# A gated delta-rule block with its values stored negated, two first-chunk copies on ScalarE, and another order of stages

## The edit

Negated values, first copies on ScalarE, another order.

The values `vt` are stored with a factor of -1 by the ScalarE copy that moves them out of PSUM. The product `y` of the first chunk reads `vt` directly, so the VectorE instruction that wrote -v to `res` for that chunk is gone, and the three other residuals add `vt` where they subtracted it. The copy of the first update into the state `st`, and that of the first chunk's output into `xo`, are made by ScalarE instead of VectorE. `res_ready` counts three steps for a head instead of four. The lists START, ORDER and TAIL are replaced as a whole; their old and new contents are cut here to the first and last lines of ORDER. The pieces of the ternary quantization (`beside`) can now hang on stages of START and TAIL too.

```diff
@@ -85,39 +85,39 @@
-    at(-1, ("intra_mm", 0), ("out", 0)) + at(0, ("p", 0), ("p_mm", 0)) + at(1, ("split_low", 1), ("silu", K), ("project", Q))
-    + at(-1, ("ks_mm", 1)) + at(0, ("vt", 1), ("t_mm", 0)) + at(-2, ("x_low", g1)) + at(3, ("load_raw", 0))
...
-    + at(0, ("state", 0), ("y_copy", 1), ("update_mm", 0)) + at(2, ("conv", K, 1)) + at(1, ("t_copy", 1), ("u_copy", 1))
-    + at(-1, ("o_turn", g1)) + at(0, ("load_wout", 0))
+    at(-1, ("y", 2)) + at(0, ("p_mm", 3)) + at(1, ("turn", K)) + at(0, ("p", 3)) + at(1, ("conv", Q, 3)) + at(0, ("silu", V1))
+    + at(1, ("silu", K)) + at(0, ("kw", 0)) + at(1, ("project", V0)) + at(0, ("t_mm", 3)) + at(2, ("split_low", 0))
...
+    + at(-1, ("o_rnorm", g1)) + at(2, ("conv", Q, 2)) + at(-1, ("o_norm", g1)) + at(0, ("q_part", 1))
+    + at(1, ("u_copy", 0), ("u_mm", 2), ("low", g0)) + at(0, ("y_copy", 1), ("qs_mm", 2))
@@ -292,14 +293,18 @@
     for q, a in enumerate(TERNARY_AT):
         beside.update(quantize(q, a))
     apart = {*START, *TAIL}
-    out = list(START)
+    out = []
+    for event in START:
+        out += [event, *beside.get(event, [])]
     for s in range(-FAR, NK - NEAR):
         for offset, stage, *n in ORDER:
             event = (stage, s + offset, *n)
             if 0 <= s + offset < NK and event not in apart:
                 out.append(event)
                 out += beside.get(event, [])
-    return out + list(TAIL)
+    for event in TAIL:
+        out += [event, *beside.get(event, [])]
+    return out
 
 
 SCHEDULE = schedule()
@@ -526,7 +531,7 @@
         low_ready, resid_mm, resid_ready, fix_mm, inv_ready = (
             signal(n, 2) for n in ("low_ready", "resid_mm", "resid_ready", "fix_mm", "inv_ready"))
         ks_mm, qs_mm, res_ready, y_mm, y_ready, upd_mm, intra_mm, qe_ready, st_ready, o_ready = (
-            signal(*n) for n in (("ks_mm", 3), ("qs_mm", 3), ("res_ready", 4), ("y_mm", 4), ("y_ready", 4), ("upd_mm", 3),
+            signal(*n) for n in (("ks_mm", 3), ("qs_mm", 3), ("res_ready", 3), ("y_mm", 4), ("y_ready", 4), ("upd_mm", 3),
                                  ("intra_mm", 4), ("qe_ready", 3), ("st_ready", 3), ("o_ready", 4)))
         gated, o_squares, o_eps, o_rnorm, o_normed, o_turn_mm, xt_ready, xt_low, out_mm, added = (
             signal(n, 2) for n in ("gated", "o_squares", "o_eps", "o_rnorm", "o_normed", "o_turn_mm", "xt_ready", "xt_low",
@@ -800,12 +805,15 @@
 
             def y(b, n):
 
-                pe.wait_ge(res_ready.sem, res_ready.at(b, n + 1))
                 if n == 0:
+                    pe.wait_ge(vt_ready.sem, vt_ready.at(b, 2))
                     pe.wait_ge(inv_ready.sem, inv_ready.at(b, 2))
                     y_ready.wait(pe, b - 1, NC)
+                else:
+                    pe.wait_ge(res_ready.sem, res_ready.at(b, n))
                 for h in range(R):
-                    last = nc.tensor.matmul(ks_at[:, h * D:(h + 1) * D], u32[b % 2][:, unit(n, h), :], res[:, h, :],
+                    given = res[:, h, :] if n else vt[b % 2][:, 0, h, :]
+                    last = nc.tensor.matmul(ks_at[:, h * D:(h + 1) * D], u32[b % 2][:, unit(n, h), :], given,
                                             start=True, stop=True)
                 last.then_inc(y_mm.sem, 1)
 
@@ -993,8 +1001,8 @@
 
             def values(a, h):
                 act.wait_ge(turn_mm.sem, turn_mm.at(a, h + 3))
-                res_ready.wait(act, a - 2, NC)
-                nc.scalar.activation(vt[a % 2][:, :, h, :], four(turn_bank[V0 + h]), ACT.Copy).then_inc(vt_ready.sem, 1)
+                res_ready.wait(act, a - 2, NC - 1)
+                nc.scalar.activation(vt[a % 2][:, :, h, :], four(turn_bank[V0 + h]), ACT.Copy, scale=-1.0).then_inc(vt_ready.sem, 1)
 
             def decay(a, _):
 
@@ -1024,6 +1032,23 @@
                 else:
                     intra_mm.wait(act, b - 1, NC)
                 nc.scalar.activation(yb[:, :, :], ks_at.rearrange("p (h d) -> p h d", h=R), ACT.Copy).then_inc(y_ready.sem, 1)
+
+            def first_state(b, n):
+                if n:
+                    return
+                act.wait_ge(upd_mm.sem, upd_mm.at(b, 1))
+                qs_mm.wait(act, b - 1, 3)
+                nc.scalar.activation(st[:, :, :].rearrange("p h d -> p (h d)"), upd_at, ACT.Copy).then_inc(st_ready.sem, 1)
+
+            def first_output(b, n):
+                if n:
+                    return
+                act.wait_ge(intra_mm.sem, intra_mm.at(b, 1))
+                if b == 0:
+                    act.wait_ge(z_mm.sem, 2)
+                    act.wait_ge(xs_low.sem, 1)
+                o_turn_mm.wait(act, b - 1, 2)
+                nc.scalar.activation(xo[:, 0, :, :].rearrange("p h d -> p (h d)"), qs_at, ACT.Copy).then_inc(o_ready.sem, 1)
 
             def q_part(b, n):
                 act.wait_ge(qs_mm.sem, qs_mm.at(b, n))
@@ -1071,7 +1096,7 @@
 
             steps(g_exp=gate_exps, x_split=split_sequence, g_rows=gate_rows, g_factors=gate_factors,
                   tap=first_tap, silu=silu, z=z, squares=norm_squares, key_tokens=key_tokens, vt=values, decay=decay,
-                  rounded=rounded, t_copy=t_copy, u_copy=u_copy, y_copy=y_copy, q_part=q_part,
+                  rounded=rounded, t_copy=t_copy, u_copy=u_copy, y_copy=y_copy, state=first_state, out=first_output, q_part=q_part,
                   o_square=o_square, x_copy=x_copy, ff_abs=ff_abs, ff_turned=ff_turned, ff_silu=ff_silu, ff_high=ff_high)
 
         @block.vector
@@ -1236,45 +1261,37 @@
 
             def residual(b, n):
 
-                if n == 0:
+                if n == 1:
                     ve.wait_ge(vt_ready.sem, vt_ready.at(b, 2))
-                    y_mm.wait(ve, b - 1, NC)
-                    nc.vector.tensor_scalar(res[:, :, :], vt[b % 2][:, 0, :, :], -1.0, None, ALU.mult).then_inc(res_ready.sem, 1)
-                    return
                 if b == 0 and n == 1:
                     ve.wait_ge(vec_ready.sem, 1)
                 ve.wait_ge(ks_mm.sem, ks_mm.at(b, n))
                 for h in range(R):
                     last = nc.vector.scalar_tensor_tensor(out=res[:, h, :], in0=ks_at[:, h * D:(h + 1) * D],
                                                           scalar=factors[:, b, n, 0, h:h + 1], in1=vt[b % 2][:, n, h, :],
-                                                          op0=ALU.mult, op1=ALU.subtract)
+                                                          op0=ALU.mult, op1=ALU.add)
                 last.then_inc(res_ready.sem, 1)
 
             def state(b, n):
 
+                if n == 0:
+                    return
                 ve.wait_ge(upd_mm.sem, upd_mm.at(b, n + 1))
+                ve.wait_ge(st_ready.sem, st_ready.at(b, n))
+                for h in range(R):
+                    last = nc.vector.scalar_tensor_tensor(out=st[:, h, :], in0=st[:, h, :], scalar=factors[:, b, n, 2, h:h + 1],
+                                                          in1=upd_at[:, h * D:(h + 1) * D], op0=ALU.mult, op1=ALU.add)
+                last.then_inc(st_ready.sem, 1)
+
+            def output(b, n):
                 if n == 0:
-                    qs_mm.wait(ve, b - 1, 3)
-                    nc.vector.tensor_copy(st[:, :, :].rearrange("p h d -> p (h d)"), upd_at).then_inc(st_ready.sem, 1)
-                else:
-                    ve.wait_ge(st_ready.sem, st_ready.at(b, n))
-                    for h in range(R):
-                        last = nc.vector.scalar_tensor_tensor(out=st[:, h, :], in0=st[:, h, :], scalar=factors[:, b, n, 2, h:h + 1],
-                                                              in1=upd_at[:, h * D:(h + 1) * D], op0=ALU.mult, op1=ALU.add)
-                    last.then_inc(st_ready.sem, 1)
-
-            def output(b, n):
+                    return
                 ve.wait_ge(intra_mm.sem, intra_mm.at(b, n + 1))
-                if b == 0 and n == 0:
-                    ve.wait_ge(z_mm.sem, 2)
-                    ve.wait_ge(xs_low.sem, 1)
-                if n == 0:
+                ve.wait_ge(qe_ready.sem, qe_ready.at(b, n))
+                if n == 1:
                     o_turn_mm.wait(ve, b - 1, 2)
-                    nc.vector.tensor_copy(xo[:, 0, :, :].rearrange("p h d -> p (h d)"), qs_at).then_inc(o_ready.sem, 1)
-                else:
-                    ve.wait_ge(qe_ready.sem, qe_ready.at(b, n))
-                    nc.vector.tensor_tensor(xo[:, n, :, :], qe[:, :, :], qs_at.rearrange("p (h d) -> p h d", h=R),
-                                            ALU.add).then_inc(o_ready.sem, 1)
+                nc.vector.tensor_tensor(xo[:, n, :, :], qe[:, :, :], qs_at.rearrange("p (h d) -> p h d", h=R),
+                                        ALU.add).then_inc(o_ready.sem, 1)
 
             def x_low(b, g):
                 ve.wait_ge(xt_ready.sem, xt_ready.at(b, g + 1))
```

More of the change, by code:

```diff
@@ L93 @@
[L93 to L112, removed]
@@ new lines @@
+    + at(0, ("u_mm", 3)) + at(3, ("load_rows", 0)) + at(-1, ("update_mm", 2), ("state", 2)) + at(2, ("split_high", 2))
```

(99 more changed lines are left out.)

230 lines of the change are left out of this document (76 added, 154 removed).

## The computation

```python
def step(state, inp):
    q_i, k_i, v_i, kcd_i, g_i, dm_i = inp
    attn = where(lower_incl, (q_i @ k_i.T) * dm_i, 0.0)
    vn = v_i - kcd_i @ state                      # v_i, kcd_i: T @ (v*beta), T @ (k*beta*exp(g))
    out = (q_i * exp(g_i)) @ state + attn @ vn
    state = state * exp(g_last) + (k_i * exp(g_last - g_i)).T @ vn
    return state, out
# state starts at zero; T = inverse of a unit lower triangular matrix of the chunk's keys
x = core * silu(z);  x = x * rsqrt(mean(x * x) + eps) * norm_weight;  x @ W_out
# then  x = layernorm(x + attn(x));  x = layernorm(x + ffn(x))
```

## The kernel as it stood

| | before |
|---|---|
| time, median of 3 | 574.66 us |
| time of the profiled execution | 576.32 us |
| span of the profile (slowest core) | 574.5 us |
| spans of the 8 cores | 567.9 to 574.5 us |
| granted clock of the cores, mean | 0.984 to 0.994 |
| TensorE matmul busy | 538.6 us (94%) |
| VectorE busy | 502.9 us (88%) |
| ScalarE busy | 439.0 us (76%) |
| GpSimd busy | 376.8 us (66%) |
| chain that ended last, TensorE | 77% |
| chain that ended last, ScalarE / VectorE / issue | 9% / 7% / 4% |

### One profiled run, no edit

How to read it: one execution, slowest core, us unless ns; L and a number is a source line. 1 busy time by engine, 2 the same in 40 slices (tenths; PEclk the granted TensorE clock), 3 DMA queues, 4 the chain that set the end, 5 groups by cost and what they waited for, 6 DMA issues and landing times.

```text
span 574.5 us, 15808 instructions; the slowest of 8 cores (567.9 to 574.5 us)
## 1 busy us (share of the span) xinstructions
PE 538.6 (94%) x5719; PEld 479.5 (83%) x5719; DVE 502.9 (88%) x1027; ACT 439.0 (76%) x1227; POOL 376.8 (66%) x448
## 2 busy tenths in 40 slices
PE   7697899999999999999999999999999999998996
PEld 5576788988898888889888979888888889887795
DVE  1897998998899999799999889999989898986675
ACT  3487789877879986968987787898787797866463
POOL 1128697687767769485867667685848482637574
PEclk9888899999999999999999999999999999999999
DMA  6115131411030222021113202020100000000001
GB/s 177 47 49 196 38 111 51 136 53 60 1 94 20 93 94 93 20 69 45 56 38 96 89 21 93 20 94 20 56 20 3 19 2 2 21 1 20 2 2 38
DMA packets 11324, 31.03 MB, mean 54 GB/s; under 512 B 1392, under 2 KB 4464, under 8 KB 11248
## 3 DMA queue, kind: packets, MB, share of 16 engines
q1 hardware_dynamic: 11104, 29.96, 16.0%
q10 hardware_dynamic: 144, 0.07, 0.0%
HBM read 29.43 MB, written 0.59 MB: 52 GB/s over the span
## 4 chain that ended last, share of the span: by engine, by line
PE 77%; ACT 9%; DVE 7%; issue 4%; DMA 2%; SPq 0%; POOLq 0%; POOL 0%; DVEq 0%; ACTq 0%
PE ps L679 14%; PE ps L860 7%; PE ps L701 7%; PE ps L834 5%; PE ps L808 5%; PE ps L718 5%; PE ps L739 4%; PE ps L750 4%; PE ps L821 4%; PE ps L793 4%; PE ps L761 3%; PE ps L767 3%; PE ps L799 3%; PE ps L891 2%; PE ps L777 2%
## 5 line engine op out<-in xcount | busy, mean ns | idle before, releaser
L1174 DVE SCALAR_TENSOR_TENSOR conv<-ps,par,conv 128x510 f32<-128x510 f32 (+2 forms) x192 | 140.6, 740 | 2.6 <-ACT conv L960 2.1
L679 PE MATMUL ps<-xb,wb 128*128 128x512 f32 x360 | 98.1, 407 | 0.1
L1222 DVE CAST_PREDICATED pl<-maskpar,ps 128x512 f16<-128x512 uint16 x96 | 67.4, 702 | 12.1 <-PE ps L750 11.1
L1014 ACT ACTIVATE t<-ps 128x512 f16<-128x512 f32 x96 | 57.9, 603 | 23.5 <-PE ps L761 22.0
L679 PEld LDWEIGHTS ps<-xb,wb 128*128 128x128 f32 x360 | 63.2, 189 | 11.2 <-issue 0.6
L1453 POOL TENSOR_TENSOR xo<-xo,zs 128x512 f32<-128x512 f32 (+1 forms) x34 | 41.9, 1233 | 34.5 <-DVE xo L1276 32.6
L1388 POOL TENSOR_TENSOR wb<-wraw,wb 128x512 fp32r<-128x512 f32 x45 | 57.1, 1280 | 8.3 <-DVE wb L1162 8.3
L1018 ACT ACTIVATE u<-ps 128x512 f16<-128x512 f32 x96 | 57.6, 600 | 3.5 <-PE ps L767 2.0
L960 ACT ACTIVATE conv<-ps,par 128x512 f32<-128x512 f32 x64 | 44.2, 692 | 20.3 <-PE ps L679 15.5
L860 PE MATMUL ps<-wo,xt 128*128 128x256 f32 x384 | 53.5, 287 | 0.0
L1393 POOL TENSOR_TENSOR wo<-wo_raw,wo 128x512 fp32r<-128x512 f32 x16 | 20.4, 1277 | 48.5 <-DVE wo L1167 48.5
(11 more groups left out here) (166 smaller groups left out, 1560.9 us busy)
## 6 DMA issues: line engine op xcount, KB each, us to landing
wraw<-in_Wqkvz SPq DMA_DIRECT2D x15, 768.0 KB, 4.5
decays<-rows_scratch SPq DMA_DIRECT2D x15, 512.0 KB, 3.8
wo_raw<-in_W_out SPq DMA_DIRECT2D x16, 256.0 KB, 3.3
ff_raw<-in_WdownT SPq DMA_DIRECT2D x1, 1024.0 KB, 8.5
ff_raw<-in_WupT SPq DMA_DIRECT2D x1, 1024.0 KB, 4.9
ff_raw<-in_WgateT SPq DMA_DIRECT2D x1, 1024.0 KB, 4.8
wraw<-in_Wqkvz SPq DMA_DIRECT2D x3, 256.0 KB, 9.5
xo<-in_xT SPq DMA_DIRECT2D x1, 512.0 KB, 5.6
```

Of the source, the lines that this page charges most:

```text
L679: last = nc.tensor.matmul(proj_bank[c][:, :], wb[a % 2][:, pw, k, c * D:(c + 1) * D], xb[:, px, k * S:(k + 1) * S], start=(i == 0), stop=( ...
L1014: nc.scalar.activation(halves(t16_, l, 0), packed(t_bank, l), ACT.Copy).then_inc(t_ready.sem, 1)
L1174: nc.vector.scalar_tensor_tensor(out=conv[c][:, back:S], in0=proj_bank[c][:, 0:S - back], scalar=tap(c, back, a), in1=conv[c][:, back:S], ...
L1222: nc.vector.copy_predicated(halves(pl[l], l, 0), mask[:, None, :, :].broadcast_to([128, NU, C // (4 << l), 2 << l]), packed(p_bank, l)).th ...
```

## Expected

TensorE was taken to bound the kernel through most of its length. About 3 us from the middle and 1.5 us from 40 to 120 us, nothing from start and tail, gave 574.7 - 4.5, about 570 us, range 561 to 579.

## On the chip

The edit cost 1.4% of the run time.

The changed kernel takes 582.69 us (median of 5 runs, 581.32 to 583.19) against 574.37 us before (median of 5 runs). The ratio is 1.0136 with a 95% interval of 1.012 to 1.0153: it is slower, and the medians are 8.3 us apart.

What follows compares the result with a forecast made beforehand.

Steps and rivals of the forecast that it cites:

- an order without any wait could win back 2.24 us in 80: Between 200 and 280 us TensorE is busy 77.76 of 80 us; four such stretches from 120 to 440 us hold about 9 us.
- The change takes no work from TensorE: Whole kernel: TensorE's work stays the same, and any gain comes through as fewer and shorter waits.
- the 3 us that the middle was to give back: Between 120 and 440 us, about 3 us of the 9 us of TensorE idle time were to be won back.
- The stretch from 40 to 120 us: TensorE idles 6.86 us of 80 there; about 1.5 us of it were to be won back.
- VectorE's relief: Three instructions fewer per head on VectorE, 19.5 us in all or 1.2 us per head, felt as fewer and shorter waits.
- the forecast of 91%: VectorE's load in the middle of the kernel was to fall from 94% to about 91%.
- The waits for the factor: TensorE's weight loads idle 12.0 us behind the factors that VectorE writes; this was to shrink.
- those for the query part: TensorE's intra-chunk products idle 6.4 us behind ScalarE's query part; this could grow, since ScalarE gets more work.
- ScalarE's copies at about 0.4 us each: Two copies per head move from VectorE to ScalarE, some 13 us in all, for which ScalarE has room.
- Start and tail together: The kernel's start and tail were to give nothing on balance, as both lists are new.
- The other side: ScalarE's state copy or a factor comes late: middle idle 4 us in 80, drain loses 2 us; slower chance 0.21.

## Looking back

### Why the prediction was wrong

**The main cause.** The new ORDER costs the time, and of it the places of a few TensorE stages: the new operations with the old lists took 575.16 us against 575.09, and the new lists and operations with TensorE's stages re-sorted in three places took 575.47 us against 575.12, while the changed kernel is at a ratio of 1.0136. A head takes 31.88 us instead of 31.36. About 0.36 us of the 0.52 is TensorE's own time: per head some 18 instead of 14 times a stage of 4-byte operands follows a short one of 16-bit operands, where the first matmul mostly takes 30 to 83 ns longer to the next start; this adds up to 1.21 instead of 0.85 us. Added 16-bit products show this cost by itself: 78 of them took 95 ns each of TensorE's time between 4-byte stages and 25 ns each between 16-bit stages. About 0.16 us is net new waiting. This split is read from start-to-start times in the traces; the three re-sorted places won back 0.25 us of TensorE's own time and 0.27 us of waits. What each of the three is worth was not measured.

Over the 14 heads from the first gate product to the last the loss is 6.7 us (mean of the cores), and from there to the end 0.3 us come back. The sum, 6.4, is a little under the interval of the ratio (6.9 to 8.8 us): between 0.5 and 2.4 us are not located. The time ahead of the first gate product differs by up to 8 us between the cores of one execution, and the two profiled executions (576.32 and 581.85 us) are only 5.5 us apart.

**TensorE bounds the kernel, and an order without any wait could win back 2.24 us in 80.** Half right. TensorE does bound it, but 97% busy does not mean 97% of its pace. At the pace of undisturbed matmuls a head needs 28.9 us of the 31.36, so 2.5 us per head, 6.3 us in 80, were lost, most of it inside rows that count as busy. The Trainium skill, page "Perfetto Trace Analysis", section "Identifying the Most-Contended Engine", says that the matmul busy share is no good measure of the distance to the roofline, because matmuls are pipelined. The traces here agree: from 120 to 440 us TensorE was busy 311.13 us after and 310.31 us before, and did 47 matmuls less.

**"The change takes no work from TensorE", and so leaves its time as it was.** This is the step that failed, and with it the 3 us that the middle was to give back. The list of instructions stayed, 5719 matmuls, but an order has a price of its own: busy time went from 538.6 to 545.1 us on the slowest cores, and twelve heads took 382.59 us instead of 376.37. I treated the new order as something that moves waits only. The stretch from 40 to 120 us, which was to give back 1.5 us, gave nothing either: on the slowest cores TensorE idled 6.89 us there after and 6.86 before.

**VectorE's relief comes through as fewer waits.** It did not. VectorE's share of the middle fell from 94% to 92% (293.23 of 320 us). That is near the forecast of 91%, though the forecast's own 1.2 us of each 31.4 us head would make it 90%. But with the old lists the same operations (VectorE at 295.88 us, 92%) left the time where it was, and so they did with the three places re-sorted. The matmuls' waits there, before the change, were for other work: the query part (ScalarE's scaled copy `qe` of a product of the queries with the state), the t copy and the squares, all on ScalarE (waits of TensorE between 120 and 440 us, core 0: us, times, longest):

```profile
PE ps L834 <- ACT qe L1034: 4.9, 10, 0.5
PE ps L750 <- ACT t L1014: 2.2, 3, 0.7
PE ps L701 <- ACT junk L985: 2.0, 3, 0.7
```

**The waits for the factor should shrink, those for the query part can grow.** Both went the other way: the weight loads of the t product idled 17.3 us behind VectorE's factor (the masked copy `pl`) after, 12.0 before (the matmuls themselves 6.6 and 3.7), and the intra-chunk product's 6.4 us behind the query part vanished. The order decided which wait there was, more than the load of the engines.

**ScalarE's copies at about 0.4 us each.** They took 378 and 381 ns. Start and tail together were put at nothing: the time from the last head's gate product to the end fell by 0.3 us; for the start, which differs by up to 8 us between the cores of one execution, the runs show no clear value.

**The other side, about 583 us by more idle time of TensorE in the middle and a longer drain.** The time came out there by chance and not in this way: the page's idle time of TensorE from 120 to 440 us is 8.9 us after and 9.7 before, and the drain (from the last gate product to the end) is 0.3 us shorter, not 2 us longer.

### What to carry to other kernels

On an engine that is busy all the time, judge an order by the start-to-start times of its instructions and not by its busy share: the same matmuls cost more in another sequence. Where short 16-bit products alternate with 4-byte ones, as here, keep stages of equal operand size together if nothing waits for them, but move a product later only after looking at who evicts it: re-sorting seven places saved 0.34 us per head of TensorE's own time and brought 0.69 us of waits, while three well-chosen ones won back the whole 0.52. When a change joins new operations to a new order, run each alone first: here the operations alone changed nothing.

### What the runs showed of the hardware

A 4-byte weight load takes 188 to 192 ns in these traces (137 to 142 for the transpositions) and a 16-bit one 98 ns. A load starts some 2 ns after the start of the matmul before it, where nothing waits. So behind a short 16-bit matmul (29 ns from start to start) the first 4-byte load starts only 28 ns ahead of its matmul, and the next load 83 ns after it; behind one of 56 ns it starts 54 ns ahead, behind a 4-byte one 109 ns. A 16-bit stage behind a 4-byte one that is not rounded shows no such loss (29 ns for its first matmul). A stage of rounded 4-byte operands (f32r: projections, gates, output products) starts some 85 ns late behind either kind, but behind a 4-byte stage the last matmul there gives way some 81 ns early. The Trainium skill, page "TensorE: Matmul & The Clock Gate", section "Weight-path perf modes — Fast Weight Load (FWL) and DoubleRow", says that the fast weight load is used for 128 weights when the operands are not 32-bit floats. The 98 ns here against 188 to 192 ns agree with that; the loads of the 4-byte transpositions lie between.

VectorE's first masked product of 16-bit operands, the same instruction before and after, took 471 ns in the mean before and 599 ns after (by form: busy, mean ns, idle before):

```profile
L1233 DVE TENSOR_TENSOR u<-a,maskpar 128x512 f16<-128x512 f16 x32 | 19.1, 599 | 6.9 <-ACT a L1018 6.5
```

In single cases it took up to 1446 ns (1256 before). The four longest cases, all near 1.44 us, each ran beside a GpSimd instruction (`a_low`) for 1.16 us of it, and with the three places re-sorted the mean is 471 ns again and the longest case 590 ns; that GpSimd lengthens it was not tried. The 32 cases add 4.1 us. VectorE's busy time fell by 5.7 us over the kernel on the slowest cores (502.9 to 497.2), not by the 19.5 us of the instructions that were taken from it; this instruction accounts for only a part of that difference.
